# Node phases of a graph network moved into the loops over adjacency slabs, and the adjacency build's scan moved from ScalarE to VectorE

### What is the reference?

```python
def appnp(x, src, dst):                        # layer 0, two hops
    norm = dinv[src] * dinv[dst]               # dinv = deg ** -0.5
    h = x
    for _ in range(2):
        agg = segment_sum(norm[:, None] * x[src], dst)
        x = 0.5 * agg + 0.5 * h
    return relu(x) @ w1.T @ w2.T               # biases left out here

def layer2(x, src, dst):
    norm = deg_inv[src] * deg_inv[dst]
    m = norm[:, None] * (x[dst] + x[dst] * x[src] @ W1.T + b)   # per edge
    return leaky_relu(segment_sum(m, ...))

x = layernorm(x + L0(x)); x = layernorm(x + L1(x))   # L1: attention, 4 heads
x = layernorm(x + L2(x)); x = layernorm(x + L3(x))   # L3: attention with edge features
```

### What does the change do?

In `dense_sum` a `follow` object takes the place of the accumulator. While TensorE multiplies slab s, the node phase of slab s - 1 runs: its transposes and matmuls stand in TensorE's order behind single units of slab s, and VectorE and ScalarE do the rest. There are three such objects, for hop 1 (`Propagate`, which also splits the result into the bf16 parts of hop 2), for layer 0 (`LeaveL0`) and for layer 2 (`LeaveL2`). They have one set of buffers each where the lanes had two. The last slab's node phase runs behind the last slab. In the build the 49 scans become VectorE operations, four behind each 128 items, and ScalarE loads two counts in each register, eight registers in place of sixteen for 16 bundles.

```diff
@@ build_adjacency, GpSimd
-                nc.gpsimd.tensor_scalar(before[:, t:t + 1], signs[:, t:t + 1], 0.5, 0.5 * CHUNKS - 1.0,
-                                        ALU.mult, ALU.add).then_inc(row_index, 1)
...
+                nc.gpsimd.tensor_scalar(before[:, t:t + 1], below[:, t:t + 1], -1.0, 0.0, ALU.add, ALU.max
                                         ).then_inc(row_index, 1)
@@ build_adjacency, VectorE
                 with dve.Fori(2, rounds) as i:
                     one_hots(s, done, i)
+                for t in range(4 * s, min(4 * s + 4, SRC_TILES)):
+                    if t > 1:
+                        dve.wait_ge(ranked, t - 1)
+                    nc.vector.tensor_scalar(junk[:, t % 2, :], base_rep[:], node[:, t:t + 1], None, ALU.is_lt, ALU.add,
+                                            accum_out=below[:, t:t + 1]).then_inc(ranked, 1)
@@ build_adjacency, ScalarE
-                    act.load(last, for_act[b:b + 1, bass.ds(i * 16, 16)])
-                    until = [act.snap(act.snap(r) & 4095, min_val=0, max_val=4095) for r in last]
-                    sixteen = i + b * 8
-                    nc.scalar.activation(junk_act[:, 0, :], base_rep[:], ACT.Sign, bias=node_before[:, bass.ds(sixteen, 1)],
-                                         scale=-1.0, accum_out=signs[:, bass.ds(sixteen, 1)]).then_inc(ranked, 1)
+                    act.load(last, for_act[b:b + 1, bass.ds(i * 8, 8)])
+                    two = [act.snap(r, min_val=0, max_val=(1 << 24) - 1) for r in last]
                     for j in range(16):
...
-                        act.wait_ge(items, until[j])
+                        act.wait_ge(items, act.snap((two[j // 2] >> 12 if j % 2 else two[j // 2]) & 4095))
@@ dense_sum, SyncE: behind the load of unit 3 of slab s
+                    if follow is not None and u == UNIT_RING - 1 and not (isinstance(s, int) and s < 2):
+                        follow.store(sp, s - 2)
@@ dense_sum, TensorE
-                pe.wait_ge(drained, s + 1)
+                if follow is None:
+                    pe.wait_ge(drained, s + 1)
+                elif not (isinstance(s, int) and s < 2):
+                    follow.A.wait(pe, s - 2, follow.drains)
                 for u in range(UNITS):
...
                     mm.then_inc(used, 1)
+                    if follow is not None and not (isinstance(s, int) and s == 0):
+                        follow.tensor(pe, u, s - 1)
...
+            if follow is not None:
+                for u in range(UNITS):
+                    follow.tensor(pe, u, FULL_SLABS)
@@ dense_sum, ScalarE
+                if follow is not None:
+                    follow.T.wait_before(act, s, 1)
+                    nc.scalar.copy(follow.features[:, 0:n], sums[h][:, 0:n]).then_inc(follow.A.sem, 1)
+                    if weights is not None:
+                        nc.scalar.copy(follow.counts[:, 0:n], totals[h][:, 0:n]).then_inc(follow.A.sem, 1)
+                    follow.scalar(act, s)
+                    return
@@ dense_sum, VectorE
+                with dve.Fori(1, FULL_SLABS // 2) as i:
+                    for h in range(2):
+                        own(i * 2 + h, h)
+                        follow.vector(dve, i * 2 + h - 2)
@@ class LeaveL2 (LeaveL0 has steps 0, 1, 2, 4, 5, Propagate step 0 alone)
+    def tensor(self, pe, u, i):
+        if u == 0:
...
+            A.wait(pe, i, 2)
+            V.wait_before(pe, i, 14)
+            for t in range(QUAD):
+                nc.tensor.transpose(self.nodes[:, t, :], self.features[:, t * P:(t + 1) * P], k.ident[:])
...
+        elif u == 1:
+            V.wait(pe, i, 1)       # transposes of cross
...
+        elif u == 2:
+            A.wait(pe, i, 3)       # matmuls with w3t
...
+        elif u == 4:
+            V.wait(pe, i, 12)      # transposes of z, the normalized rows
...
+        elif u in (5, 6):          # matmuls of 512 columns with w_all, two tiles each
@@ build
-                split_nodes(core, "hop1", k.scaled, parts, k.x, k.dinv)
-                dense_sum(core, k, "hop1", parts, acc)
-                propagate_nodes(core, k, acc)
-                split_nodes(core, "hop2", k.scaled, parts)
-                dense_sum(core, k, "hop2", parts, acc)
-            leave_l0(core, k, ins, acc, k.x1, k.table1, k.dst1)
+                split_nodes(core, "hop1", k.scaled, parts, k.x, k.dinv)
+                dense_sum(core, k, "hop1", parts, None, follow=Propagate(core, k, parts_after))
+            with core.own_sems():
+                dense_sum(core, k, "hop2", parts_after, None,
+                          follow=LeaveL0(core, k, ins, k.x1, k.table1, k.dst1))
...
-                dense_sum(core, k, "l2", parts, acc, weights)
-            leave_l2(core, k, ins, acc, k.x2, k.table3, k.dst3, k.x_skip)
+                dense_sum(core, k, "l2", parts, None, weights,
+                          LeaveL2(core, k, ins, k.x2, k.table3, k.dst3, k.x_skip))
```

More of the change, by code:

```diff
@@ L879, in drain @@
                 last.then_inc(drained, 1)
+            if follow is not None:
+                follow.prepare_scalar(act)
             with act.Fori(0, FULL_SLABS // 2) as i:
@@ L889, in _ @@
             nc.vector.memset(slot_weights[:], 0.0)
+            if follow is not None:
+                follow.prepare_vector(dve)
             def own(s, h):
@@ L915, in _ @@
                 nc.vector.tensor_copy(slot_weights[:, 0:3], slot_parts[:, :, D]).then_inc(slot_split, 1)
[L916 to L919, removed]
+            if follow is None:
+                with dve.Fori(1, FULL_SLABS // 2) as i:
+                    for h in range(2):
+                        own(i * 2 + h, h)
+                own(FULL_SLABS, 0)
+            else:
+                with dve.Fori(1, FULL_SLABS // 2) as i:
+                    for h in range(2):
+                        own(i * 2 + h, h)
+                        follow.vector(dve, i * 2 + h - 2)
+                own(FULL_SLABS, 0)
+                for s in range(FULL_SLABS - 2, FULL_SLABS + 1):
+                    follow.vector(dve, s)
         @block.gpsimd
         def _(pool):
-            nc.gpsimd.memset(acc[:, :, NODES_PAD:], 0.0)
+            if follow is None:
+                nc.gpsimd.memset(acc[:, :, NODES_PAD:], 0.0)
+            else:
+                follow.transfers(pool)
 LANES = range(2)
@@ L971, in rows_of @@
     return dram[bass.ds(i * (QUAD * P), QUAD * P), :].rearrange("(t p) f -> p t f", p=P)
[L974 to L1024, removed]
@@ new lines, with __init__, allocate, load_weights @@
+class Propagate:
+    drains = 1
+    def __init__(self, core, k, parts):
+        self.core, self.nc, self.k, self.parts = core, core.nc, k, parts
+    def allocate(self, ctx):
+        core = self.core
+        self.features = core.sb(ctx, "hop_features", [P, QUAD * P])
+        self.weighted = core.sb(ctx, "hop_weighted", [P, QUAD, D])
+        self.rest = core.sb(ctx, "hop_rest", [P, QUAD, D])
+        self.c_acc = core.sb(ctx, "hop_c_acc", [P, TILES])
+        self.c_self = core.sb(ctx, "hop_c_self", [P, TILES])
+        self.nodes = core.ps(ctx, "hop_nodes", [P, QUAD, D])
+        self.slot_ps = core.ps(ctx, "hop_slot_ps", [P, SLOTS])
+        self.slot_turned = core.ps(ctx, "hop_slot_turned", [P, D + 1])
+        self.coeff = core.sem("hop_coefficients")
+        self.A = Steps(core, "hop_scalar", 3)
+        self.T = Steps(core, "hop_tensor", 1)
+        self.V = Steps(core, "hop_vector", 5)
+    def load_weights(self, sp):
+        pass
+    def store(self, sp, i):
+        pass
+    def store_end(self, sp):
+        pass
+    def prepare_tensor(self, pe):
+        self.T.start(pe)
+    def prepare_scalar(self, act):
+        self.A.start(act)
+    def prepare_vector(self, dve):
+        nc, k = self.nc, self.k
+        self.V.start(dve)
+        nc.vector.memset(self.features[:], 0.0).then_inc(self.coeff, 1)
+        nc.vector.scalar_tensor_tensor(out=self.c_acc[:], in0=k.dinv[:], scalar=0.5, in1=k.dinv[:],
+                                       op0=ALU.mult, op1=ALU.mult).then_inc(self.coeff, 1)
+        dve.wait_ge(self.coeff, 2)
+        nc.vector.tensor_scalar(self.c_self[:], self.c_acc[:], 0.5, None, ALU.add).then_inc(self.coeff, 1)
+        dve.wait_ge(self.coeff, 3)
+    def transfers(self, pool):
+        pass
+    def tensor(self, pe, u, i):
+        if u == 0:
+            self.A.wait(pe, i, 1)
+            self.V.wait_before(pe, i, 1)
+            for t in range(QUAD):
+                mm = self.nc.tensor.transpose(self.nodes[:, t, :], self.features[:, t * P:(t + 1) * P],
+                                              self.k.ident[:])
+            mm.then_inc(self.T.sem, 1)
+    def of_quad(self, i):
+        count = SRC_TILES - (QUADS - 1) * QUAD if isinstance(i, int) and i == QUADS - 1 else QUAD
+        return bass.ds(i * QUAD, count), count
+    def scalar(self, act, i):
+        nc = self.nc
+        at, n = self.of_quad(i)
+        self.V.wait(act, i, 3)
```

(271 more changed lines are left out.)

468 lines of the change are left out of this document (105 added, 363 removed).

### Where does the old version spend its time?

How to read it: one execution, slowest core, us unless ns; L and a number is a source line. 1 busy time by engine, 2 the same in 40 slices (tenths; PEclk the granted TensorE clock), 3 DMA queues, 4 the chain that set the end, 5 groups by cost and what they waited for, 6 DMA issues and landing times. The chain is left out here.

```text
span 5496.2 us, 85560 instructions
## 1 busy us (share of the span) xinstructions
PE 3526.7 (64%) x17964; PEld 2126.5 (39%) x17965; DVE 2870.3 (52%) x9217; ACT 2232.2 (41%) x4798; POOL 1791.4 (33%) x1946
## 2 busy tenths in 40 slices
PE   3555555699699863576666642999664455555553
PEld 1222211344344452465566641333332333333333
DVE  8777777100300032455565556000255788888886
ACT  5888887100100012455555532000112455556553
POOL 2011010000000004777777710000005777777740
PEclk8667776899799855555555555999867788888885
DMA  2222222566366413444444302555326666666642
GB/s 100 90 92 92 93 90 95 152 199 197 98 196 196 135 39 73 79 79 79 79 78 79 79 16 83 162 167 172 96 89 185 200 199 201 201 200 201 199 133 73
DMA packets 792785, 696.16 MB, mean 127 GB/s; under 512 B 188237, under 2 KB 733265, under 8 KB 792194
## 3 DMA queue, kind: packets, MB, share of 16 engines
q1 hardware_dynamic: 719793, 511.29, 32.2%
q0 software_dynamic: 72912, 183.94, 12.7%
HBM read 582.33 MB, written 112.61 MB: 126 GB/s over the span
## 5 line engine op out<-in xcount | busy, mean ns | idle before, releaser
L1597 POOL DMA_INDIRECT l_rows<-l_table,l_index x1664 | 1644.3, 988 | 630.0 <-issue 489.3
L833 PE MATMUL hop_dense<-hop_units,l_parts 128*128 128x512 f16 (+1 forms) x3822 | 782.5, 367 | 2.3 <-DMA hop_units<-adjacency 1.5
L1739 PE MATMUL l_sums<-l_hot,l_message 128*128 128x128 f32 x3328 | 630.2, 360 | 235.8 <-DVE l_message L1774 131.3
L663 PE MATMUL adj_count_ps<-adj_pair,adj_pick 128*128 128x392 f16 x1616 | 507.2, 453 | 380.8 <-ACT adj_count_ps L692 350.5
L1739 PEld LDWEIGHTS l_sums<-l_hot,l_message 128*128 128x128 f32 x3328 | 567.7, 263 | 335.7 <-issue 262.2
L1826 DVE TENSOR_TENSOR l_acc<-l_acc,l_sums 128x128 f32 x1664 | 450.4, 284 | 180.4 <-PE l_sums L1739 121.8
L833 PEld LDWEIGHTS hop_dense<-hop_units,l_parts 128*128 128x128 bf16 x3822 | 361.4, 98 | 419.4 <-DMA hop_units<-adjacency 1.9
L559 DVE TENSOR_SCALAR adj_pair<-adj_iota,adj_now 128x392 f16<-128x392 f16 x1616 | 509.9, 316 | 0.0
L557 DVE TENSOR_SCALAR adj_pick<-adj_iota,adj_now 128x128 f16<-128x128 f16 x1616 | 400.8, 248 | 195.9 <-PE adj_count_ps L663 181.8
L663 PEld LDWEIGHTS adj_count_ps<-adj_pair,adj_pick 128*128 128x128 f16 x1616 | 177.0, 110 | 708.0 <-issue 589.1
L1667 ACT ACTIVATE l_hot<-iota,local_dst 128x128 f32<-128x128 f32 x1248 | 397.0, 388 | 120.5 <-PE l_sums L1739 116.2
(11 more groups left out here) (383 smaller groups left out, 4107.8 us busy)
## 6 DMA issues: line engine op xcount, KB each, us to landing
hop_units<-adjacency SPq DMA_DIRECT2D x168, 768.0 KB, 4.6
l_target<-l_dst_table SPq DMA_DIRECT2D x832, 96.0 KB
adjacency<-adj_stage SPq DMA_DIRECT2D x98, 784.0 KB, 3.3
l_units<-adjacency SPq DMA_DIRECT2D x84, 768.0 KB, 4.4
l_local_all<-local_rows SPq DMA_DIRECT2D x416, 128.0 KB
l_rows<-l_table,l_index POOLq DMA_INDIRECT x1664
hop_units<-adjacency SPq DMA_DIRECT2D x24, 896.0 KB, 5.0
l_target<-l_dst_table SPq DMA_DIRECT2D x832, 2.0 KB
```

The costliest lines, as they stand in the source:

```text
L663: nc.tensor.matmul(count_ps[:, bass.ds(bank_at, PAIRED)], pick[:, r, :], pair[:, r, :], start=False, stop=False, skip_group_check=True).th ...
L833: mm = nc.tensor.matmul(sums[h][:, 0:n], parts[:, t, part, :], edges, start=first and part == 0, stop=False)
L1597: nc.gpsimd.indirect_dma_start(out=rows[:, r, c, :], out_offset=None, in_=table, in_offset=bass.IndirectOffsetOnAxis(ap=index[:, r * GROUP ...
L1739: mm = nc.tensor.matmul(sums[h][:, 0, c, :], message[:, h, c, :], hot[:, h, c, :], start=True, stop=True)
```

### How fast was the old version?

| what | us |
|---|---|
| median of 3 runs (5495.27 to 5498.1) | 5497.72 |
| the profiled execution, own time | 5497.85 |
| its span in the profile | 5496.2 |
| adjacency build, bundles leaving PSUM | 56 to 942 |
| hop 1, slabs | 996 to 1413 |
| node phase and split behind hop 1 | 1413 to 1472 |
| hop 2, slabs | 1472 to 1888 |
| node phase of layer 0 | 1888 to 2086 |
| layer 2, slabs | 3419 to 3903 |
| node phase of layer 2 | 3903 to 4162 |

### What happened to the run time?

The edit saved 6.4% of the run time.

The changed kernel takes 5144.72 us (median of 4 runs, 5142.86 to 5150.93) beside 5497.91 us before (4 runs): ratio 0.9359, 95% interval 0.9343 to 0.9375. The profiled execution took 5142.86 us, its span is 5141.2 us.

A forecast was written before the change was run, and what follows sets the result against it. TensorE was taken to bound the slabs, waits between engines the node phases, and ScalarE to be busiest in the build. Savings of 103, 99, 42 and 45 us sum to 289, giving 5208 us, range 5130 to 5310.

The forecast's parts named there:

- the longest wait, 6.16 us of VectorE's statistics: Full slabs: the longest wait between two steps, 6.16 us, lies across two units of about 4 us each, so TensorE never stands still.
- The feared loss of the clock: Hop 2 and layer 2: waits inside slabs lower the clock towards 0.55, kernel about 6000 us; chance of slower 0.04.
- Layer 0: Node phase behind hop 2: 198 us become about 95, with the last two quads' chains bare, saving 103 us.
- Layer 2: Its node phase: 259 us become about 160, with two bare chains of 28 us less what they hide, saving 99 us.
- Hop 1: Node phase behind hop 1: 59 us become about 7 us of transposes and two chains of 8, saving 42 us.
- Build: ScalarE, busiest, loses 48 us of scans, some 17 of reads and table loads, part of 90 of issue; 45 us saved.
- A sum of 289 us: Whole kernel: the savings of layer 0, layer 2, hop 1 and the build together, giving about 5208 us.

### Why was the prediction right, and where its sizes were off?

**The main cause.** Some 298 of the 355 us come from the node phases of hop 1, layer 0 and layer 2 (52.2, 102.3 and 143.6 us by stage). They had run behind their stages, bound by waits between engines, at a granted clock of 0.51 to 0.68. Spread behind single units of the next slab, their waits elapse while TensorE multiplies, and only TensorE's own work is paid, at a granted clock of 0.98 to 1.00: a slab of hop 2 grew from 32.38 to 37.85 us, one of layer 2 from 37.96 to 44.82 us, with TensorE busy in all of the latter. Running the phases in the slab loop is not what brings it: with the same operations all behind the first unit of the next slab the kernel took 5464.5 us, 320 more, and hop 2 with layer 0 and layer 2 were both longer than before the change. There each layer 0 phase cost 13.1 us more than when spread: 7.9 of waits, and 5.2 because the clock fell behind the first wait, to a granted 0.50. And without layer 0's bias matmuls a slab of hop 2 took 35.51 us in place of 37.85, so TensorE's work is the price. Put shortly, TensorE bounds the spread slabs. The build gave another 66 us, by its register loads (below), and layer 1 took 10 back.

**Step by step.**

- *That the longest wait, 6.16 us of VectorE's statistics, fits under two units, so that TensorE does not stand still in a full slab.* Right: the two units take 9 us in layer 2, and no wait is left in its full slabs. In the short last slab, where the two take 2.7 us, TensorE waits 5.16 us at the same place. The feared loss of the clock did not come; it is 0.98 to 1.00 there.
- *Layer 0: 126 us of TensorE at a clock of 0.55 are about 70 at 0.99, and two chains stay bare; 103 us saved.* Right in size: 102.3 us, 5.47 us a quad (71 us for 13).
- *Layer 2: 99 us saved.* The direction was right, the size a third too low: 143.6 us. TensorE's own work had been put at 100 to 125 us; 13 quads at 6.86 us are 89. With two bare chains (node phases with no full slab over them) of 28 us that made 156 to 181, of which the forecast took 160, so little was taken off for the last two quads' work, though it lies inside those chains. The 11 spread quads cost 75 us, and from the end of the last full slab (3756.2 us) to the next layer (3812.2 us) it is 56 us, 11 of which were the short slab's own; 75 + 45 = 120 us of a phase of 263.
- *Hop 1: 59 us become 7 of transposes and two chains of 8, 42 us saved.* These terms make 23 us and so a saving of 36, not 42. Measured are 52.2 us: the slabs hardly grew, and the chain left at the end is about 4 us from the last transposes to the next stage's first transfer, in place of two chains of 8 us.
- *Build: 45 us saved, because ScalarE is busiest and loses 48 us of scans, some 17 of reads and table loads, and part of 90 of issue.* The sum was low (66 us). That ScalarE's time sets the build's was right: with the scans left on it and two counts per register its issue fell by 69.5 us and the build by 69.8. The step that failed is the scans: moving them brought nothing beside the packed counts. With two counts per register and the scans left on ScalarE the build took 816.1 us; with the scans moved as well, 819.5; with the scans moved and sixteen registers, 870.4; before, 885.8. The time lay in the register loads with their masks: ahead of each group of 16 bundles ScalarE stood still for 2.2 us (105.8 us over the 48 groups behind the first), with half the registers for 0.77 us (36.9 over 48). The eight table loads, 10.3 us, did not go with the scans either; they stand ahead of the copies now. The scans' 57 us (48.4 and 9.1 of reads) did not come off, as ScalarE waits 87 us for TensorE in their place: neither VectorE (734 of 820 us busy) nor ScalarE (705) is full, and TensorE still stands still for both. More than half of these waits lie behind VectorE's bursts of four scans: the twelve longest behind the first copy, 3.4 to 4.9 us each and 47 us together, all end about 10 us after a burst begins, and with the scans back on ScalarE no such wait is longer than 0.7 us. Another place for the scans on VectorE was not tried.
- *A sum of 289 us.* It was 353 by the medians; the terms for layer 2 (45 us), the build (21) and hop 1 (10) were too small, and the 10 us that layer 1 lost were not in it.

**Not foreseen.** Layer 1, whose code did not change, takes 10 us longer after the change. It follows the scans' place: 1340.5 to 1342.9 us in the four traced kernels with the scans on VectorE, 1330.9 us with them back on ScalarE and 1332.1 before. What GpSimd's gathers show in it, first in the changed kernel, then with the scans back on ScalarE:

```profile
L1657 POOL DMA_INDIRECT l_rows<-l_table,l_index x832 | 833.0, 1001 | 259.2 <-issue 243.9 <-ACT l_index L1707 8.7 <-DMA l_rows<-l_table,l_index 6.7
```

```profile
L1661 POOL DMA_INDIRECT l_rows<-l_table,l_index x832 | 826.7, 994 | 259.3 <-issue 246.6 <-DMA l_rows<-l_table,l_index 6.4 <-ACT l_index L1711 6.2
```

Each gather takes 7 to 8 ns less, 6.3 us over 832. Moving the scans also shortens GpSimd's program in the build, by one instruction for each of 49 tiles, but no run tells why a later loop of GpSimd feels it, and in layer 3 the same gathers take 983 ns before and after; the cause stays open. The move as a whole cost 14 us: 5130.98 us without it, 5144.72 with it.

### What carries over to other kernels?

A phase that is bound by waits between engines is worth hiding under a phase that TensorE bounds, if its steps stand in TensorE's order with at least as much other work between two of them as the longest wait takes: here 9 us of units covered a wait of 6.16, and 2.7 us did not. Put in as one block, it cost more here than a phase of its own, which had interleaved two quads. Price it then by TensorE's own operations at the clock of the host phase, once for each hidden piece, and let the last pieces stand bare. Where an engine's idle time is put down to issue ahead of one instruction, look at its register loads first, before its arithmetic is moved to another engine.

### What did the runs show of the hardware?

- ScalarE stood still for 2.2 us ahead of an instruction behind a load of sixteen registers and their masks, and 0.77 us behind one of eight without masks (means of 48 groups). In the changed kernel the shifts and masks, now one set for each bundle, did not show: idle time put down to issue ahead of the copies is 2.4 us over 784 of them.
- Single f32 operations among bf16 matmuls ran at the upper level of the clock (four transposes 0.60 us), and, with the phase as one block, behind 2.56 us of standing still at the lower (1.11 us, granted clock 0.50 from there to the next unit, against 1.00 in the unit ahead of the phase). The Trainium skill, "TensorE: Matmul & The Clock Gate", Part 1, says that the array's clock is halved by default and that activity releases it; the trace agrees, with these numbers.
